# One pass over batches 0 to 3, then one over 4 to 7, in a fused decoder layer

## The chip, the cores and the metric

The kernel runs on one core of one Trainium2 chip. The time is device microseconds (us) of one execution, and the median of several is compared. One execution was also recorded by the hardware profiler, and every time below comes from that record. The engines are PE (TensorE, matrix products), DVE (VectorE), ACT (ScalarE), POOL (GpSimd) and SP (SyncE, which only issues DMAs here). Each runs its own list of instructions in order, and semaphores join the lists.

## The reference

The input is x (8 batches, 128 tokens, 256 features), a context of the same shape and the weights. Three blocks follow each other, each closed by "add x, then layer norm" over the features:

```
h   = rmsnorm(x) * norm_w
Q,K,V = h @ W.T + h @ A.T @ B.T / 16        # 16 heads of 128, low rank 16
Q,K = rope(Q), rope(K)
P   = softmax(Q K.T / sqrt(128) + causal window of 64)
x   = layernorm(x + x + lora_proj(P V, wo, oA, oB))
# recurrence over the tokens, one state (aa, bb, pp) for each batch and channel, v = context
y_t = (e1*aa + e2*v_t) / (e1*bb + e2);  aa, bb, pp = decayed state plus the new token
x   = layernorm(x + y)                       # k of the recurrence is x
gate, up, down = cubic splines through control points, 1024x256, 1024x256, 256x1024
x   = layernorm(x + (silu(x @ gate.T) * (x @ up.T)) @ down.T)
```

All products are made in fp32 quality: each factor is split into a high and a low part in the format of the fast products, and three products are summed (hi hi, hi lo, lo hi; helper `product`, L334).

## The kernel before

**Attention.** A unit is one head for one group of four batches (group 0 is batches 0 to 3, group 1 is 4 to 7). There are 32 units. They come pair of heads by pair of heads: for pair p the slots c = 0, 1 are its two heads for group 0 and c = 2, 3 the same heads for group 1. The first and the last pair are written out, the six between run in a hardware loop. Slot s on PE (L445) makes Q and K of unit s (`project`), the scores of unit s-1, the transposed probabilities of s-2, the output projection of s-3, in slots 1 and 3 V for the pair and group (`values`), and the product of probabilities and V for s-2 (`probs_v`). So a unit passes through four slots, and each engine works on several units at a time.

Beside this, each pair's weights are prepared while the pair before runs: a low-rank product on PE, its sum with the loaded weight on DVE (`sum_weights`, L888), the high part on ACT, the low part on POOL (L1282). One eighth of the spline weights is made in slot 2 of each pair: coefficients on POOL (L1305, L1314), six products on PE (L403, L405), the first piece copied from PSUM to the SBUF tile `made` by ACT, the second laid over it by DVE (L926), high parts by ACT, low parts by DVE from `made` (`low_spline`, L873).

In a slot ACT copies the two halves of Q and of K crosswise (L629, L630), POOL multiplies the crossed copies by the sine (L1276), DVE the straight ones by the cosine (L880) and adds the two (L902). DVE finds the row maximum (L940), ACT exponentiates (L652), DVE inverts the sums (L947), POOL normalises (L1286).

**Banks.** Q, K, V, low-rank and spline products take turns in four PSUM banks (`ring`); PE takes a bank when the one that read it last has counted `blk_free`. The output projection of a pair's two heads is summed in `wo_bank`, and after every pair and group DVE adds it to the SBUF tile `acc` (`add_to_acc`, L911).

**After attention.** Only when the last heads are done is the first layer norm of a group made (DVE sums, POOL the inverse root, L1364), x turned to channels by PE (L532), and the recurrence run: four chunks, chunk n being group n//2 and channels n%2. A chunk is a chain over three engines: ACT copies k, DVE scans the running maximum (L1081), DVE and ACT make the exponents, DVE scans bb and aa (L1113, L1119), POOL makes products with e_old, e_new and the context, DVE inverts the denominator (L1124) and makes y (L1142). PE turns y back (L546), the second norm follows, x is turned again (L554), and `ffn` runs eight blocks for group 0 and eight for group 1. Chunks 0 and 1 run before group 0's blocks, chunks 2 and 3 on DVE, ACT and POOL among them. A block is `gate` and `up` (12 products), tanh on ACT, two DVE steps (L1163, L1167), high part on ACT, low part on POOL (L1422), and `down` (12 products).

## Time and profile before

Three runs took 445.50, 443.20 and 444.92 us (median 444.92). The profiled execution took 443.55 us, its span, from first to last instruction, is 441.8 us. By stage, with how much of it each engine was busy:

| stage, us from the span's start | length | PE | DVE | ACT | POOL | granted PE clock |
|---|---|---|---|---|---|---|
| 0 to 17.9, loads and start | 17.9 | 3.7 | 7.6 | 8.2 | 3.8 | 1.00 |
| 17.9 to 307.5, 32 slots | 289.6 | 278.7 | 253.0 | 206.5 | 181.5 | 0.99 |
| 307.5 to 355.3, last heads, norms, chunks 0 and 1 | 47.8 | 17.1 | 42.3 | 14.6 | 17.3 | 0.69 |
| 355.3 to 399.9, feed-forward of group 0, chunks 2 and 3 | 44.6 | 38.2 | 41.8 | 18.9 | 29.9 | 0.95 |
| 399.9 to 441.8, feed-forward of group 1, end | 41.9 | 34.3 | 20.5 | 9.1 | 12.2 | 0.95 |

Busy times of different stages have different limits, so the table is read row by row. A granted clock of 1.00 is the 2.4 GHz level all the time and 0.50 the 1.2 GHz level.

### The profile page before, as it was taken

The page shows a single profiled execution, that of the slowest core. Times are in us where ns is not written, and L with a number is a line of the kernel's source. Part 1 is how long each engine was busy: PE and PEld are TensorE (multiplying, and loading weights), DVE is VectorE, ACT ScalarE, POOL GpSimd, SP SyncE. Part 2 cuts the span into 40 slices and gives each one's busy share as a digit, 9 for nine tenths or more (in the row PEclk, how much of TensorE's full clock was granted, in tenths as well). Part 3 has the DMA queues.
Part 4 walks back from the last instruction along what each step waited for, and adds up shares of the span by engine and source line. Part 5 has one row for each costly group of instructions (what it writes and reads, how often), then busy time and mean ns, then how long its engine had stood idle before and what let it go on. Part 6 is the DMA issues. An engine that isn't in the chain of part 4 may idle for free. (4 is left out here: it accounts for less than half of the span.)

```text
span 441.8 us, 7994 instructions
## 1 busy us (share of the span) xinstructions
PE 372.0 (84%) x2416; PEld 335.8 (76%) x2416; DVE 365.2 (83%) x556; ACT 257.2 (58%) x638; POOL 244.8 (55%) x202
## 2 busy tenths in 40 slices
PE   0786999999999999999999999999620398969993
PEld 0575989989989889998998988999510277858882
DVE  1679889989889897998898989998699999986434
ACT  4565777767858758667785785776343075213230
POOL 2365667557657647656764745774236339941431
PEclk9999999999999999999999999999885588999998
DMA  8721112103101202110310320000000000000101
GB/s 236 230 71 56 36 53 74 38 0 98 62 0 72 76 12 71 53 36 12 106 42 0 96 64 1 0 1 2 1 0 0 0 1 0 0 2 0 49 0 48
DMA packets 9794, 18.81 MB, mean 43 GB/s; under 512 B 1648, under 2 KB 5616, under 8 KB 9776
## 3 DMA queue, kind: packets, MB, share of 16 engines
q1 hardware_dynamic: 9344, 18.00, 13.3%
q10 hardware_dynamic: 432, 0.59, 0.5%
q8 instruction: 9, 0.15, 0.1%
q14 instruction: 9, 0.07, 0.1%
HBM read 17.53 MB, written 1.05 MB: 42 GB/s over the span
## 5 line engine op out<-in xcount | busy, mean ns | idle before, releaser
L1276 POOL TENSOR_TENSOR turned<-turned,cst 128x512 f32<-128x512 f32 x64 | 84.9, 1343 | 21.1 <-ACT turned L630 20.7
L1286 POOL TENSOR_TENSOR prob<-prob,row_inv 128x512 f32<-128x512 f32 x32 | 33.3, 1042 | 53.3 <-DVE row_inv L947 53.3
L339 PE MATMUL ring<-xt_hi,wqk_hi 128*128 128x512 f32 x128 | 53.8, 420 | 7.7 <-DVE v_now L917 5.8
L652 ACT ACTIVATE prob<-s_bank,neg_max 128x128 f32<-128x128 f32 x128 | 45.2, 370 | 21.9 <-DVE neg_max L940 21.8
L880 DVE TENSOR_TENSOR straight<-ring,cst 128x512 f32<-128x512 f32 x64 | 43.7, 682 | 15.8 <-ACT turned L630 15.6
L340 PE MATMUL ring<-xt_lo,wqk_hi 128*128 128x512 f32 x128 | 51.3, 401 | 0.0
L341 PE MATMUL ring<-xt_hi,wqk_lo 128*128 128x512 f32 x128 | 51.1, 399 | 0.0
L629 ACT ACTIVATE turned<-ring 64x512 f32<-64x512 f32 x64 | 38.1, 595 | 9.8 <-PE ring L341 7.8
L339 PE MATMUL wo_bank<-wo_hi,ot_hi 128*128 128x256 f32 x128 | 39.0, 304 | 3.3 <-DVE ot_lo L873 3.3
L630 ACT ACTIVATE turned<-ring 64x512 f32<-64x512 f32 x64 | 37.8, 591 | 0.8
L339 PE MATMUL ring<-wv_hi,xt_hi 128*128 128x256 f32 x128 | 35.9, 281 | 1.2 <-POOL wv_lo L1282 1.2
L434 PE MATMUL to_bank<-pt,v_now 128*128 128x128 f32 x256 | 35.2, 281 | 1.4 <-ACT pt L674 1.4
L340 PE MATMUL wo_bank<-wo_lo,ot_hi 128*128 128x256 f32 x128 | 36.3, 284 | 0.0
L341 PE MATMUL wo_bank<-wo_hi,ot_lo 128*128 128x256 f32 x128 | 36.3, 284 | 0.0
L1282 POOL TENSOR_TENSOR wqk_lo<-w_sum,wqk_hi 128x512 fp32r<-128x512 f32 x15 | 19.5, 1300 | 30.2 <-ACT wqk_hi L635 24.2
L341 PE MATMUL ring<-wv_hi,xt_lo 128*128 128x256 f32 x128 | 35.9, 280 | 0.0
L340 PE MATMUL ring<-wv_lo,xt_hi 128*128 128x256 f32 x128 | 35.7, 279 | 0.0
L416 PEld LDWEIGHTS s_bank<-k_t,q_t 128*128 128x128 f32 x256 | 33.5, 191 | 2.7
L339 PEld LDWEIGHTS ring<-xt_hi,wqk_hi 128*128 128x128 f32 x128 | 24.6, 193 | 13.5 <-DVE v_now L917 5.7
L434 PEld LDWEIGHTS to_bank<-pt,v_now 128*128 128x128 f32 x256 | 32.6, 195 | 2.6 <-ACT pt L674 1.9
L416 PE MATMUL s_bank<-k_t,q_t 128*128 128x128 f32 x256 | 33.7, 274 | 0.0
L834 ACT ACTIVATE v_now<-ring 128x512 f32<-128x512 f32 x16 | 9.5, 597 | 36.9 <-PE ring L341 36.9
(172 smaller groups left out, 1158.0 us busy)
## 6 DMA issues: line engine op xcount, KB each, us to landing
w_raw<-in_w_qkv_dram SPq DMA_DIRECT2D x8, 768.0 KB, 4.1
lb_raw<-in_lora_b_dram SPq DMA_DIRECT2D x27, 96.0 KB, 2.1
...
v_t<-in_ctx_t_dram SPq DMA_DIRECT2D x1, 1024.0 KB, 11.1
...
```

The source lines that it names most:

```text
L339: pe.matmul(dst, lh, rh, start=first, stop=False, skip_group_check=True)
L340: pe.matmul(dst, lh, rl, start=False, stop=False, skip_group_check=True)
L341: return pe.matmul(dst, ll, rh, start=False, stop=last, skip_group_check=True)
L416: mm = pe.matmul(s_bank[:, T * b:T * b + T], q_t[par][:, b, :], k_t[par][:, b, :], start=False, stop=True, skip_group_check=True)
L434: mm = pe.matmul(to_bank[:, T * b:T * b + T], v_now[g][:, b, DH * hh:DH * hh + DH], pt[:, b, :], start=True, stop=True)
L629: copy(flat[0:64, :], bank[64:128, :], ACT.Copy)
L630: copy(flat[64:128, :], bank[0:64, :], ACT.Copy).then_inc(blk_mid, 1)
L652: ins = copy(prob[par][:, b, :], s_bank[:, T * b:T * b + T], ACT.Exp, bias=neg_max[:, b:b + 1], scale=1.0, accum_out=row_sum[:, b:b + 1])
L880: v.tensor_tensor(straight[m][:, :, :], ring[k % RING][:, :].rearrange("p (b t) -> p b t", b=GB), rope_cos[m].unsqueeze(1).to_broadcast([P ...
L1276: gp.tensor_tensor(turned[m][:, :, :], turned[m][:, :, :], rope_sin[m].unsqueeze(1).to_broadcast([P, GB, T]), ALU.mult).then_inc(turned_re ...
L1282: gp.tensor_tensor(dst, w_sum[:, parity, :], high.bitcast(F32), ALU.subtract).then_inc(w_ready, 1)
L1286: gp.tensor_tensor(prob[par][:, :, :], prob[par][:, :, :], row_inv[:, :].unsqueeze(2).to_broadcast([P, GB, T]), ALU.mult).then_inc(prob_re ...
```

## The change

The units are put in another order. Slots 0 to 15 are all 16 heads for group 0, slots 16 to 31 all 16 heads for group 1, and everything is written out without a loop. Pairs of heads are numbered n = 0 to 15; n of 8 and more are the second pass.

- **Weights.** The weights of a pair are prepared once, in the first pass, with all work of a pair falling on two slots instead of four. High and low parts of a pair lie in one of two tiles (`wset`). SP writes the sets of pairs 0 to 5 to a scratch tensor in HBM (`stash`, 1.5 MB for Q, K and V and 0.5 MB for the output of each pair). In the second pass the sets of pairs 6 and 7 are still there and are used first; POOL issues the loads of the six others (`fetch_qkv`, `fetch_o`). Low-rank products are two of 256 columns for each of four weights.
- **Output projection.** `wo_bank` is summed over all 16 heads; DVE reads it once per group (`add_residual`) and `acc` is gone.
- **Spline weights.** They are made in the second pass, an eighth in each pair's two slots. The second piece is laid over the first in PSUM, and high and low parts are read from there; `made` and its copy are gone, and the bank is held until the low part is done.
- **Second pass.** The sum of K's two parts moves from DVE to POOL (`add_keys`), the copy of V from DVE to ACT. The first norm of group 0, its turns and chunks 0 and 1 are cut into steps that stand at the ends of slots 17 to 30.
- **Around the passes.** At the start the low-rank products stand before the turns of x, and x comes in two loads on ACT's queue. After the last slot y of group 0, its second norm and its feed-forward come first, with the last units, group 1's norm and chunks 2 and 3 placed among the feed-forward blocks of group 0. The feed-forward of group 1 is as before.

```diff
--- before.py
+++ after.py
-UNITS = PAIRS * GROUPS * 2
+PHASE = 2 * PAIRS
+UNITS = GROUPS * PHASE
+STASHED = PAIRS - 2
...
+    for s in range(UNITS):
+        n, odd = s // 2, s % 2
+        order += [("proj", s, 0), ("proj", s, 1)]
+        if s < PHASE:
+            if not odd:
+                if n + 1 < PAIRS:
+                    order += [("lora", WQ, n + 1), ("lora", WK, n + 1)]
+                order += [("v", n, 0), ("lora", WO, n)]
+            else:
+                if n + 1 < PAIRS:
+                    order += [("lora", WV, n + 1)]
+                order += [("v", n, 1)]
+            if s == 3:
+                order += [("x", 1, 0), ("x", 1, 1)]
+        else:
+            p = n - PAIRS
+            if not odd:
+                order += [("spline", p, 0), ("v", n, 0), ("spline", p, 1)]
+            else:
+                order += [("spline", p, 2), ("v", n, 1)]
...
+            def load_qk(n):
+                wait_for(sp, w_summed[WQ], n)
+                wait_for(sp, w_summed[WK], n)
+                sp.dma_start(early[:, 0:1024], w_qkv[n, :, 0:1024]).then_inc(got_raw[WQ], 16)
+
...
+            def stash_qkv(n):
+                for kind in (WQ, WK, WV):
+                    sp.wait_ge(w_ready[kind], n + 1)
+                sp.dma_start(stash[n, :, 0:3072], wset[n % 2][:, 0:6, :].rearrange("p a n -> p (a n)")
+                             .bitcast(F32)).then_inc(stashed_qkv[n % 2], 16)
...
-            def out_project(u, p, c):
-                g, hh = c // 2, c % 2
-                wait_for(pe, ot_ready, u + 1)
-                if hh == 0:
-
-                    wait_for(pe, w_ready, 4 * p + 4)
-                    if not (isinstance(u, int) and u == 0):
-                        wait_for(pe, acc_added, 1 + 4 * p + 2 * g)
+            def out_project(u):
+                n, hh = u // 2, u % 2
+                pe.wait_ge(ot_ready, u + 1)
+                if n < PAIRS:
+                    pe.wait_ge(w_ready[WO], n + 1)
+                elif n > PAIRS + 1:
+                    pe.wait_ge(back_o[n % 2], 16 * ((n - PAIRS) // 2))
+                if u == PHASE:
+                    pe.wait_ge(resid, 2)
+                at = u % PHASE
                 for b in range(GB):
                     o = (ot_hi[:, b, :], ot_lo[:, b, :])
-                    mm = product(wo_bank[b // 2][:, 256 * (b % 2):256 * (b % 2) + 256], o,
-                                 [wo[part][:, hh, :] for part in range(2)], hh == 0 and b % 2 == 0, hh == 1)
+                    wo = [wset[n % 2][:, 2 * WO + part, 256 * hh:256 * hh + 256] for part in range(2)]
+                    mm = product(wo_bank[b // 2][:, 256 * (b % 2):256 * (b % 2) + 256], o, wo,
+                                 at == 0 and b % 2 == 0, at == PHASE - 1)
                 mm.then_inc(wo_full, 1)
...
+            def slot(s):
+                n, odd, p = s // 2, s % 2, s // 2 - PAIRS
+                project(s, 0)
+                project(s, 1)
+                if s > 0:
+                    scores(s - 1)
+                if s > 1:
+                    turn_probs(s - 2)
+                if s >= PHASE:
+                    spline_weights(p, 2 if odd else 0)
+                if s > 2:
+                    out_project(s - 3)
+                if s < PHASE and n + 1 < PAIRS:
+                    if odd:
+                        lora(WV, n + 1)
+                    else:
+                        lora(WQ, n + 1)
+                        lora(WK, n + 1)
+                values(n, odd)
+                if s > 1:
+                    probs_v(s - 2)
+                if not odd:
+                    if s < PHASE:
+                        lora(WO, n)
+                    else:
...
-            def add_to_acc(u, p, g):
-
-                wait_for(dve, wo_full, u + 1)
-
-                wait_for(dve, acc_added, 1 + 4 * p)
-                for j in range(2):
-                    part = acc[:, GB * g + 2 * j:GB * g + 2 * j + 2, :]
-                    v.tensor_tensor(flat3(part), wo_bank[j][:, :], flat3(part), ALU.add).then_inc(acc_added, 1)
-
...
+            def add_residual(g):
+
+                dve.wait_ge(wo_full, PHASE * (g + 1))
+                for j in range(2):
+                    part = flat3(x_raw[:, GB * g + 2 * j:GB * g + 2 * j + 2, :])
+                    v.scalar_tensor_tensor(part, part, 2.0, wo_bank[j][:, :], ALU.mult, ALU.add).then_inc(resid, 1)
...
             def low_spline(p, w):
-                wait_for(dve, fw_hi_ready, 3 * p + w + 1)
-                dst, src = weight_views(w, p, 1)
-                low(dst, src, weight_views(w, p, 0)[0]).then_inc(fw_ready, 1)
+                dve.wait_ge(fw_hi_ready, 3 * p + w + 1)
+                bank = bank_of(("spline", p, w))
+                dst, src = weight_views(w, p, 1, bank)
+                low(dst, src, weight_views(w, p, 0, bank)[0]).then_inc(fw_ready, 1)
...
+            def add_keys(u):
+
+                pool.wait_ge(turned_ready, 2 * u + 2)
+                pool.wait_ge(cos_done, 2 * u + 2)
+                pool.wait_ge(scores_ready, u - 1)
+                gp.tensor_tensor(k_t[u % 2][:, :, :], straight[1][:, :, :], turned[1][:, :, :], ALU.add
+                                 ).then_inc(k_ready, 1)
...
+            def fetch_qkv(n):
+
+                wait_block(pool, "v", n - 2, 1)
+                pool.wait_ge(stashed_qkv[n % 2], 16 * (STASHED // 2))
+                gp.dma_start(wset[n % 2][:, 0:6, :].rearrange("p a n -> p (a n)"),
+                             stash[pair_at(n), :, 0:3072].bitcast(F32R)).then_inc(back_qkv[n % 2], 16)
...
+            def slot(s):
+                n, odd, p = s // 2, s % 2, s // 2 - PAIRS
+                sine(s, 0)
+                sine(s, 1)
+                if s >= PHASE:
+                    add_keys(s)
+                elif odd:
+                    low_weights(WO, n)
+                if s > 0:
+                    normalise(s - 1)
+                if s < PHASE and n + 1 < PAIRS:
+                    if odd:
+                        low_weights(WV, n + 1)
+                    else:
+                        low_weights(WQ, n + 1)
+                        low_weights(WK, n + 1)
+
+                if s == 0:
+                    rms_inverse(1)
+                if s >= PHASE and odd and n + 2 < 2 * PAIRS:
+                    fetch_qkv(n + 2)
+                if not odd and n > PAIRS + 1:
+                    fetch_o(n)
+                if s >= PHASE - 1 and n < 2 * PAIRS - 1 and odd:
+                    make_coef(p + 1)
+                    low_coef(p + 1)
...
```

POOL in one slot of the loop's kind before (slot 1 of a pair and the start of slot 2): the sine of Q and K, the spline coefficients, the normalisation, the low part of the coefficients, then the next slot.

```order
L1276 TENSOR_TENSOR turned<-turned,cst 128x512 x2
L1305 TENSOR_TENSOR coef<-spline_tab,knot_rows 96x512
L1286 TENSOR_TENSOR prob<-prob,row_inv 128x512
L1314 TENSOR_TENSOR coef_lo<-coef,coef_hi 96x512
L1276 TENSOR_TENSOR turned<-turned,cst 128x512 x2
L1286 TENSOR_TENSOR prob<-prob,row_inv 128x512
L1282 TENSOR_TENSOR wo_lo<-w_sum,wo_hi 128x512
```

POOL in slot 25 and the start of slot 26 of the changed kernel; `unit_bufs` holds Q, K, V and the probabilities, `early` the recurrence.

```order
L1334 TENSOR_TENSOR turned<-turned,cst 128x512 x2
L1342 TENSOR_TENSOR unit_bufs<-straight,turned 128x512
L1353 TENSOR_TENSOR unit_bufs<-unit_bufs,row_inv 128x512
L1430 DMA wset<-stash 128x3072
L1370 TENSOR_TENSOR coef<-spline_tab,knot_rows 96x512
L1375 TENSOR_TENSOR coef_lo<-coef,coef_hi 96x512
L1403 TENSOR_TENSOR early<-early 128x4x128
L1408 TENSOR_TENSOR early<-early 128x4x128
L1334 TENSOR_TENSOR turned<-turned,cst 128x512 x2
```

The slot has gained the sum of K (L1342), a load of weights (L1430) and two steps of the recurrence (L1403, L1408), and no low part of a weight stands in it any more.

DVE at the end of the recurrence of group 0 before, from the last inversion to the low part of the turned x.

```order
L1124 RECIPROCAL straight<-turned 128x512
L1142 TENSOR_TENSOR straight<-turned,straight 128x512
L911 TENSOR_TENSOR acc<-wo_bank,acc 128x512 x2
L1148 TENSOR_TENSOR x_raw<-s_bank,x_raw 128x512
L1148 TENSOR_TENSOR x_raw<-to_bank,x_raw 128x512
L1004 BN_STATS stats<-x_raw 128x6 x4
L1007 BN_AGGR mean_var<-stats 128x2 x4
L1004 BN_STATS stats<-acc 128x6 x4
L1007 BN_AGGR mean_var<-stats 128x2 x4
L1017 TENSOR_SCALAR x_raw<-x_raw,mean_var,ln_inv 128x256 x4
L1017 TENSOR_SCALAR x_raw<-acc,mean_var,ln_inv 128x256 x4
L873 TENSOR_TENSOR xt_lo<-s_bank,xt_hi 128x512
```

DVE from the last product of y (the first row, L1138) after the last slot of the changed kernel to the first feed-forward block (L1162).

```order
L1138 TENSOR_TENSOR early<-early 128x512
L1149 TENSOR_TENSOR x_raw<-ring,x_raw 128x512 x2
L1017 BN_STATS stats<-x_raw 128x6 x4
L1020 BN_AGGR mean_var<-stats 128x2 x4
L992 TENSOR_REDUCE neg_max<-s_bank 128x4
L1034 TENSOR_SCALAR x_raw<-x_raw,mean_var,ln_inv 128x256 x4
L941 TENSOR_TENSOR ot_lo<-to_bank,ot_hi 128x512
L941 TENSOR_TENSOR xt_lo<-ring,xt_hi 128x512 x2
L999 RECIPROCAL row_inv<-row_sum 128x4
L941 TENSOR_TENSOR ot_lo<-to_bank,ot_hi 128x512
L1162 SCALAR_TENSOR_TENSOR turned<-straight,ring 128x512
L1166 TENSOR_TENSOR turned<-ring,turned 128x512
```

The norm of group 1 (the rows on `acc`) has left this place, and the maximum, the inversion and the low parts of the last two units have come in.

DVE at the start of group 0's feed-forward before, from the last low part of x to the third block; the scans (L1081) begin chunks 2 and 3.

```order
L873 TENSOR_TENSOR xt_lo<-to_bank,xt_hi 128x512
L1081 SCALAR_TENSOR_TENSOR scan_bufs<-decay_tab,scan_bufs 128x516
L1090 SCALAR_TENSOR_TENSOR v_now<-scan_bufs,decay 128x512
L1107 TENSOR_SCALAR scan_bufs<-v_now 128x4x128
L1099 SCALAR_TENSOR_TENSOR q_t<-scan_bufs,sm 128x512
L1163 SCALAR_TENSOR_TENSOR prob<-v_now,ring 128x512
L1167 TENSOR_TENSOR prob<-ring,prob 128x512
L1081 SCALAR_TENSOR_TENSOR acc<-decay_tab,w_sum 128x516
```

DVE of the changed kernel there, from the second block (L1162, L1166) to the scans (L1088).

```order
L1162 SCALAR_TENSOR_TENSOR turned<-straight,ring 128x512
L1166 TENSOR_TENSOR turned<-ring,turned 128x512
L1078 MEMSET unit_bufs 128x4
L1080 MEMSET unit_bufs 128x4 x3
L1034 TENSOR_SCALAR x_raw<-x_raw,mean_var,ln_inv 128x256 x4
L1162 SCALAR_TENSOR_TENSOR turned<-straight,ring 128x512
L1166 TENSOR_TENSOR turned<-ring,turned 128x512
L1088 SCALAR_TENSOR_TENSOR early<-decay_tab,early 128x516
L1099 SCALAR_TENSOR_TENSOR early<-early,decay 128x4x128
L1088 SCALAR_TENSOR_TENSOR unit_bufs<-decay_tab,unit_bufs 128x516
```

The first scan has moved from before the first block to behind the third, and a step on each chunk (L1107) is gone.

## Rows read from the trace of the kernel before

**Rows 1.** Stages: stretch, length, busy time of each engine (instructions), PE clock, DMA.
```profile
0.00:17.90 17.90, 3.71 (x16) 3.27 (x17) 7.60 (x10) 8.23 (x17) 3.84 (x8) 1.00 0.92 277
17.90:307.50 289.60, 278.71 (x1900) 254.90 (x1901) 253.02 (x383) 206.48 (x542) 181.54 (x144) 0.99 0.14 44
307.50:355.30 47.80, 17.11 (x103) 15.10 (x102) 42.25 (x69) 14.59 (x31) 17.25 (x16) 0.69 0.00 0
355.30:399.90 44.60, 38.16 (x210) 32.88 (x208) 41.80 (x49) 18.91 (x34) 29.91 (x21) 0.95 0.00 1
399.90:441.80 41.90, 34.34 (x192) 29.66 (x192) 20.52 (x45) 9.05 (x16) 12.24 (x13) 0.95 0.08 26
```

**Rows 2.** Waits of PE, whole span: total us, times, longest.
```profile
PE s_bank L546 <- DVE straight L1142: 22.3, 2, 20.3
PE s_bank L554 <- DVE x_raw L1017: 7.3, 2, 5.4
```

**Rows 3.** Timeline of PE in two slots of the loop: start, duration, line, operation.
```profile
108.01 0.48 PE L339 MATMUL ring<-xt_hi,wqk_hi 128*128 128x512 f32 x1
...
112.36 0.36 PE L339 MATMUL wo_bank<-wo_hi,ot_hi 128*128 128x256 f32 x1
...
113.87 0.40 PE L370 MATMUL ring<-la,lb 96*128 96x256 f32 x2
114.11 0.39 PE L403 MATMUL ring<-coef_hi,phi 96*128 96x512 f32 x1
...
115.03 1.06 PE L434 MATMUL to_bank<-pt,v_now 128*128 128x128 f32 x8
115.85 0.48 PE L403 MATMUL ring<-coef_hi,phi 96*128 96x512 f32 x1
...
122.62 0.28 PE L339 MATMUL ring<-wv_hi,xt_hi 128*128 128x256 f32 x1
...
125.43 0.56 PE L354 MATMUL ring<-lb,la 96*128 96x128 f32 x4
```

**Rows 4.** Timeline of SP: the same load in two turns of the loop.
```profile
99.48 0.33 SPq L274 DMA_DIRECT2D w_raw<-in_w_qkv_dram  x1
...
135.79 0.33 SPq L274 DMA_DIRECT2D w_raw<-in_w_qkv_dram  x1
```

**Rows 5.** Groups of POOL: count, busy us, mean ns, idle before.
```profile
L1276 POOL TENSOR_TENSOR turned<-turned,cst 128x512 f32<-128x512 f32 x64 | 84.9, 1343 | 21.1 <-ACT turned L630 20.7
L1286 POOL TENSOR_TENSOR prob<-prob,row_inv 128x512 f32<-128x512 f32 x32 | 33.3, 1042 | 53.3 <-DVE row_inv L947 53.3
L1305 POOL TENSOR_TENSOR coef<-spline_tab,knot_rows 96x512 f32<-96x512 f32 x8 | 14.0, 1750 | 0.0
```

**Rows 6.** Timeline of DVE: the same three instructions in two pairs.
```profile
119.91 4.25 DVE L873 TENSOR_TENSOR fw_lo<-made,fw_hi 128x256 f32 x3
...
300.88 1.29 DVE L873 TENSOR_TENSOR fw_lo<-made,fw_hi 128x256 fp32r<-128x256 f32 x3
```

**Rows 7.** Timeline of DVE behind attention, from y of chunk 1 to chunk 2.
```profile
343.78 0.69 DVE L1142 TENSOR_TENSOR straight<-turned,straight 128x512 f32<-128x512 f32 x1 [0.30 <-POOL turned L1403]
344.39 1.28 DVE L911 TENSOR_TENSOR acc<-wo_bank,acc 128x512 f32<-128x512 f32 x2
...
348.86 1.37 DVE L1004 BATCH_NORM_STATS2 stats<-acc 128x6 f32<-128x256 f32 x4
...
352.07 1.38 DVE L1017 TENSOR_SCALAR x_raw<-acc,mean_var,ln_inv 128x256 f32<-128x256 f32 x4 [0.28 <-POOL ln_inv L1364]
...
355.34 1.23 DVE L1081 TENSOR_TENSOR_SCAN scan_bufs<-decay_tab,scan_bufs 128x516 f32<-128x516 f32 x1 [0.16 <-ACT scan_bufs L780]
```

**Rows 8.** Group of DVE, columns as in group 5.
```profile
L1124 DVE RECIPROCAL straight<-turned 128x512 f32<-128x512 f32 x4 | 13.4, 3350 | 0.1
```

**Rows 9.** DMA issues: operation, count, KB each, median us from issue to landing.
```profile
w_raw<-in_w_qkv_dram SPq DMA_DIRECT2D x8, 768.0 KB, 4.1
...
v_t<-in_ctx_t_dram SPq DMA_DIRECT2D x1, 1024.0 KB, 11.1
```

1819 lines of the change are left out of this document (937 added, 882 removed).

## The prediction, before the change was run

> **What bounds the kernel now.** I read the stages first [rows 1]. In the 32 slots PE is busy 278.7 of 289.6 us at the full clock: this stretch is made of PE work, and only fewer products or smaller gaps shorten it. In the 47.8 us behind it PE is busy 17.1 and DVE 42.3: DVE, ACT and POOL hand chunks 0 and 1 to each other. Then comes the feed-forward of group 0 with DVE busy 41.8 of 44.6, since chunks 2 and 3 run among the blocks there; that of group 1 is the blocks alone. PE's waits [rows 2] confirm the second stage: 20.3 us for y and 5.4 for x of the second norm. So the reader is to see one stretch bound by PE, one by a chain, one by DVE, and the change moves work out of the chain into the first.
>
> **Price of a slot.** The timeline of PE [rows 3] splits into pieces, each from one row's start to the next: projections, mask, scores and transposes 4.35 (108.01 to 112.36), output projection 1.51 (to 113.87), one low-rank bank of two 256-column products 0.24, two spline banks 0.92 (to 115.03), product with V 0.82 (to 115.85), V of a pair and group 2.81 (122.62 to 125.43). What every unit needs is 4.35 + 1.51 + 0.82 = 6.68. A pair before is four units (26.7), two V (5.6), three spline banks (1.4) and low-rank products (est. 1.3): 35.0, and the loop's period is 36.3 [rows 4], so PE waits 1.3 a pair.
>
> **The sum, against the profiled span of 441.8 us** (the run took 443.55, so 1.75 lie outside; the median of the runs is 444.92, 1.4 more).
>
> 1. *Start, −2.* 17.9 us go before the first slot [rows 1]. The low-rank products stand now before the turns of x, and x is split in two loads on another queue, so both sides of the first projection come earlier. I can price neither order exactly: at worst the queues change places and it costs 4, at best 4 are won; I take −2.
>
> 2. *Slots, −6.* A pair of the first pass is 2 × 6.68 + 2.81 + 4 × 0.24 = 17.1; one of the second 2 × 6.68 + 2.81 + 1.38 = 17.6. Eight of each are 277.4, against 8 × 35.0 = 280: −2.6. The work hardly shrinks, since each weight was prepared once before too. The waits of 8 × 1.3 = 10.4 go if no new one comes. In the first pass all work on weights falls on two slots of 17.1 us. DVE has there four cosines, four sums, two each of maxima, copies of V and low parts, and four weight sums: 18 steps of about 0.69 [rows 7], 12.4, and a low-rank low part; it fits. In the second pass the tight engine is POOL: per slot two sines 2.69, the sum of K by the same price 1.34, the normalisation 1.04, half of the coefficients and their low part at most 1.75 [rows 5], and in the nine slots 22 to 30 also 12 recurrence steps at 1.34, 1.8 a slot. That is 8.6 before the loads that it issues, against PE's 8.8. DVE has less in this pass (the sums of K and weights and the copies of V are gone, some 5 us a slot remain), but its two inversions of chunk 0 and 1 take 3.35 each [rows 8]; they stand last in slots 27 and 30, where the cosine of the next slot waits behind them, and that is the DVE part of the waits. PE will wait there at times; I take +6 for the pass, two thirds of a us in each of nine slots, and 0.9 for the turns of x for chunks 0 and 1, now among the slots. −2.6 − 10.4 + 6 + 0.9 = −6.1. Bounds: −12 with no waits at all, +18 of rival B.
>
> What the loads add is a wait: POOL waits until V of the pair in the odd slot has been made before it issues a load into that pair's tile. Behind it on POOL stand the coefficients of the next pair, the recurrence steps and the next sine, and PE waits for the latter one slot later. By PE's pieces V is done some 8 us into the slot; POOL comes to the load after sine, sum and normalisation, 5.1 of work that starts when the projections, some 3 of the 4.35, are done: both about 8, so I cost the wait at nothing. A load of 1.5 MB must land in some 18 us. The nearest rows give 4.1 us for 768 KB and 11.1 for 1 MB [rows 9]: 8.2 to 16.6 for 1.5 MB, hidden either way; no row shows a load that POOL issues. All transfers of a second-pass pair, 2 MB in 17.6 us, are 119 GB/s, and in the first pass 2 MB of writes and some 1.2 MB of loads are 187; at the start 277 were moved [rows 1].
>
> 3. *From the last slot to the first feed-forward block, −31.* 47.8 go. What is left is the end of the chain: the copies of the unit before 1.6 (two steps of 0.69 and a handover), y of chunk 1 0.7, and then what took 344.47 to 355.34 = 10.9 us before [rows 7], less group 1's part, its sum into acc 1.28, its statistics and aggregates 1.57, its norm 1.38 with the wait of 0.28: 6.4 remain. New in that place are the last two units: a maximum 0.7, est. 1.5 of exponents that stand on ACT ahead of x's copies, and 4.5 for PE's work queued before the first block (normalisation 1.04, an output projection 1.51, a product 0.82, two copies). One more for PE at the lower clock: this gap had a mean of 0.69 [rows 1]. 16.4, so −31.4. Bounds: −34 if the last units lie wholly beside the norm, −26 if all of it is in line.
>
> 4. *Feed-forward of group 0, +11.* Before, the first scan of chunk 2 started with the first block (355.34) and the stage ended 44.6 later, with DVE busy nearly all the time. Now the scan stands on DVE behind three blocks, and it needs x of group 1 turned and copied: on PE four gates and ups, one down, the last output projection and the turns. A block is 34.3/8 = 4.3 of PE in the undisturbed stage [rows 1], two thirds of it gate and up (twice the columns): 4 × 2.9 + 1.4 + 1.5 + 0.9 + a copy of 0.7 = 16. So scan 2 starts 16 us after the first block instead of with it. Behind it stand five blocks instead of eight, 3 × 2 × 0.69 = 4.1 less, and two DVE steps (L1107) are gone, est. −1. 16 − 4.1 − 1 = +10.9; I take +10.8. This is the price for the hole: chunks 2 and 3 start later against the blocks. Bounds: +3 if PE's blocks keep filling the time and DVE is quicker without its neighbours, +16 if nothing behind the scan gets shorter.
>
> 5. *Feed-forward of group 1 and end, 0*: written as before, 41.9.
>
> 441.8 − 2 − 6.1 − 31.4 + 10.8 = 413.1; with 1.75 outside 414.9; with 1.4 to the median 416.
>
> **Rule and row on the shared port.** Three low parts of spline weights took DVE 4.25 us beside POOL's sine and 1.29 in a pair without it [rows 6]: about 1 us lost per step. The changed kernel reads these parts from PSUM, which would save some 3 us of DVE a pair, hidden behind PE's 17.6. It puts more pairs of the same sort side by side, though: the sum of K on POOL, and recurrence steps on both. The Trainium skill, in "SBUF — State Buffer", Who interferes with whom, states it as an exclusive lock: a DVE operation with two SBUF inputs and a POOL operation that reads SBUF shut each other out for the whole instruction. The trace agrees with its 4.25 against 1.29. By that rule POOL's 8.6 us a slot are a lower bound, which makes rival B dearer than a sum of lone durations would.
>
> **Rivals.**
> B, *POOL paces the second pass.* In slots 22 to 30 POOL has 8.6 us of its own; two recurrence steps a slot that each lose 1 us against DVE and an issue of a load would make 10.8 instead of 8.8, 9 × 2 = 18 us: 416 + 18 = 434. For it: sine and normalisation stand behind recurrence steps in POOL's list, and rows 6. Against: POOL was busy only 181.5 of 289.6 before, and K has one slot of slack.
> C, *the parts pack better.* The feed-forward of group 0 costs +3 and the second pass has no waits: 416 − 7.8 − 6 = 402. For it: DVE there loses three blocks and two steps, and its scans took 1.2 to 2.2 us for the same work beside POOL. Against: the chain of a chunk has waits that no load explains.
> D, *slower: loads of weights arrive late.* Six loads, each with 18 us. From 18 us on each us more is six us of PE; at 25 us it is 6 × 7 = 42: 458. For it: POOL issues them while it is the fullest engine, and no row prices that. Against: rows 9. The Trainium skill, "SBUF — State Buffer", SBUF: two separate sides, says that descriptors of a DMA issued from POOL are written by POOL itself and wait while DVE holds the port; no run here shows such a load. That rule would bring D about, if DVE's steps fill POOL's gaps.
> E, *no net gain*: B and the worst bounds of 3 and 4 together, 445.
>
> **How the numbers follow.** A 0.62 (416; with the smaller of its bounds 408 to 428), B 0.18, C 0.12, D 0.05, E 0.03. The range of 399 to 436 leaves out D, E, a third of B's spread and a quarter of C's, under 2 in 10. Half a per cent, 2.2 us, is what a measurement can tell from no change. Faster: A, B and C, 0.92; same 0.03; slower 0.05.
>
> **What would show it.** The first projection at about 16 us; pairs of 17.1 us in the first pass and 17.6 in the second; waits of PE for POOL's sum of K or probabilities in slots 22 to 30 only, 6 us in all (18 would be B); some 16 us with PE below the full clock from the last slot to the first block; 55 us from the first block of group 0 to the first of group 1, with the first scan of chunk 2 some 16 us in; loads from the stash that land in under 17 us. A pair of the first pass above 19 us, or PE waiting for a stash load, would make the forecast wrong; so would a feed-forward of group 0 as long as before, on the other side.

## The result

The changed kernel took 432.5 us (median of four runs, 431.1 to 433.1) against 444.87 of the kernel before (four runs, 443.2 to 445.5): a ratio of 0.9723, 95% interval 0.9687 to 0.9759. It is 12.4 us faster, where 29 were forecast. The profiled execution took 432.8 us with a span of 431.0.

The stages of the changed kernel, in the columns of [rows 1] (busy time of PE, of its weight loads, of DVE, ACT and POOL, then the granted PE clock, the busy share of the DMA engines and their GB/s); the 32 slots are split into slots 0 to 3, 4 to 21, and 22 to 31.

```profile
0.00:18.63 18.63, 4.16 (x14) 2.86 (x15) 8.40 (x12) 8.94 (x18) 6.40 (x10) 1.00 0.84 268
18.63:57.70 39.07, 32.35 (x184) 28.30 (x184) 27.29 (x40) 23.51 (x62) 24.71 (x21) 0.96 0.46 171
57.70:212.90 155.20, 155.20 (x1094) 143.89 (x1091) 116.68 (x204) 113.75 (x301) 115.52 (x94) 1.00 0.37 127
212.90:311.50 98.60, 90.78 (x606) 81.35 (x604) 72.92 (x102) 73.39 (x188) 84.25 (x70) 1.00 0.34 109
311.50:328.86 17.36, 12.01 (x77) 11.30 (x75) 8.81 (x22) 5.58 (x16) 3.85 (x5) 0.80 0.00 1
328.86:387.00 58.14, 44.42 (x232) 37.67 (x230) 45.69 (x65) 21.09 (x37) 32.29 (x24) 0.87 0.00 1
387.00:431.00 44.00, 36.81 (x192) 31.54 (x192) 20.54 (x45) 9.07 (x16) 12.22 (x13) 0.89 0.07 25
```

Against the forecast's own steps:

| stage, us | before | forecast | after | missed by |
|---|---|---|---|---|
| start | 17.9 | 15.9 | 18.6 | 2.7 |
| 32 slots | 289.6 | 283.5 | 292.9 | 9.4 |
| last slot to first block | 47.8 | 16.4 | 17.4 | 1.0 |
| feed-forward, group 0 | 44.6 | 55.4 | 58.1 | 2.7 |
| feed-forward, group 1 | 41.9 | 41.9 | 44.0 | 2.1 |
| span | 441.8 | 413.1 | 431.0 | 17.9 |

The hole closed by 30.4 us, nearly as forecast. PE's work in the slots is 32.35 + 155.20 + 90.78 = 278.3 us, which is the forecast's 277.4 and 0.9. Undisturbed pairs took 17.11 us in the first pass (slots of 8.88 and 8.23) and 17.59 in the second (9.11 and 8.48), where 17.1 and 17.6 were forecast. What is missing is idle time of PE: in the second row 39.07 − 32.35 = 6.7, in the fourth 98.60 − 90.78 = 7.8, and none at all in the 155 us between. PE's waits over the whole span, columns as in [rows 2], say for whom:

```profile
PE ring L403 <- POOL la L1496: 9.8, 1, 9.8
PE s_bank L360 <- POOL inner_lo L1442: 5.8, 1, 5.8
...
PE ring L360 <- DVE straight L947: 4.0, 1, 4.0
PE ring L450 <- POOL coef_lo L1375: 3.6, 4, 1.5
PE ring L360 <- DVE fw_lo L941: 3.3, 4, 1.8
```

The two waits of 20.3 and 5.4 [rows 2] are gone. 9.8 is the start, where PE waits for the low part of the low-rank factor; 4.0 is one wait in slot 2 for a cosine; 3.6 and 3.3 stand in slots 23 to 31, for the spline coefficients and for banks that the spline's low parts hold; 5.8 is a block of group 0's feed-forward.

The timelines show what stands in front of each. DVE, ACT and POOL come to the end of a slot's list when PE is already in the next slot. DVE, at the start, at the end of slot 1 (PE is in slot 2) and at the end of slot 26:

```profile
10.66 1.89 DVE L964 SCALAR_TENSOR_TENSOR early<-ring,early 128x512 f32<-128x512 f32 x3 [5.26 <-PE ring L403]
12.46 3.17 DVE L1040 TENSOR_SCALAR unit_bufs<-x_raw,rms_inv 128x256 f32<-128x256 f32 x4
...
39.62 4.05 DVE L1040 TENSOR_SCALAR early<-x_raw,rms_inv 128x256 f32<-128x256 f32 x4
43.59 0.68 DVE L947 TENSOR_TENSOR straight<-ring,cst 128x512 f32<-128x512 f32 x1
...
264.76 2.25 DVE L1099 SCALAR_TENSOR_TENSOR early<-early,decay 128x512 f32<-128x512 f32 x1
266.93 1.68 DVE L1109 SCALAR_TENSOR_TENSOR early<-early,sm 128x512 f32<-128x512 f32 x1
```

POOL, at the start and at the end of slot 22:

```profile
7.42 2.35 POOL L1496 TENSOR_TENSOR la<-unit_bufs,la 32x1024 fp32r<-32x1024 f32 x1 [6.59 <-ACT la L875]
9.86 0.19 POOL L1361 TENSOR_SCALAR mean_sq<-sum_sq 128x4 f32<-128x4 f32 x1
10.14 1.02 POOL L1364 TENSOR_TENSOR rms_inv<-mean_sq,half 128x4 f32<-128x4 f32 x1
...
226.73 1.18 POOL L1398 TENSOR_TENSOR early<-early,v_t 128x512 f32<-128x512 f32 x1 [4.11 <-ACT early L743]
```

ACT, behind slot 22:

```profile
225.34 0.63 ACT L741 ACTIVATE early<-early 128x512 f32<-128x512 f32 x1 [2.52 <-DVE early L1099]
...
226.66 0.60 ACT L664 ACTIVATE turned<-ring 64x512 f32<-64x512 f32 x1
```

PE, at the first projection, in slot 2 and at the first block of group 1:

```profile
18.63 0.76 PE L360 MATMUL ring<-xt_hi,wset 128*128 128x512 f32 x1 [1.61 <-issue]
19.19 0.63 PE L361 MATMUL ring<-xt_lo,wset 128*128 128x512 f32 x1
...
44.42 0.55 PE L360 MATMUL ring<-wset,xt_hi 128*128 128x256 f32 x1 [4.04 <-DVE straight L947]
...
387.00 0.79 PE L360 MATMUL ring<-xt_hi,fw_hi 128*128 128x512 f32 x1 [1.42 <-DVE xt_lo L941]
387.59 0.63 PE L361 MATMUL ring<-xt_lo,fw_hi 128*128 128x512 f32 x1
```

At the start PE's low-rank products wait for the low part on POOL, which ends at 9.77; behind them DVE makes three weight sums (10.66) and only then the norm of x (12.46), whose inverse root is done at 11.16. The first projection comes at 18.63. The four norm steps of group 1's x stand from 39.62 to 43.59 ahead of the cosine for which PE waits until 44.42. ACT stands at an exponent (225.34) while the copies of the next Q (226.66) are queued behind it. And PE's first products at 18.63 and 387.00, both behind idle time, take 0.63 us where others of their size take 0.40.

The loads of the second pass, in the columns of [rows 9]:

```profile
wset<-stash POOLq DMA_DIRECT2D x6, 1536.0 KB, 7.9
...
wset<-stash POOLq DMA_DIRECT2D x6, 512.0 KB, 4.3
```

7.9 us against the 18 that were there, and no wait of PE names a load: rival D is out.

### The profile page after: what moved, and what is told of

Same layout as the page of the kernel before. It is cut to its first block, busy times and chain, and to the rows that moved or that the text cites. A ratio compares the mean times of both kernels' runs of the same rounds, so it can differ in the third digit from the quotient of the medians.

```text
span 431.0 us, 7173 instructions
## 1 busy us (share of the span) xinstructions
PE 375.7 (87%) x2384; PEld 336.9 (78%) x2384; DVE 300.3 (70%) x490; ACT 255.3 (59%) x634; POOL 279.2 (65%) x234
## 2 busy tenths in 40 slices
DMA packets 13860, 43.33 MB, mean 101 GB/s; under 512 B 1600, under 2 KB 5568, under 8 KB 12288
## 4 chain that ended last, share of the span: by engine, by line
PE 58%; DVE 11%; POOL 9%; issue 8%; ACT 4%; POOLq 0%; DVEq 0%; ACTq 0%
PE ring L360 10%; PE ring L362 10%; PE ring L361 10%; PE to_bank L478 5%; PE s_bank L461 4%; PE wo_bank L360 3%; PE wo_bank L361 3%; PE wo_bank L362 3%; PE to_bank L470 2%; DVE straight L947 2%; PE ring L403 1%; POOL unit_bufs L1353 1%; POOL coef L1370 1%; PE s_bank L458 1%; DVE stats L1017 1%
## 5 line engine op out<-in xcount | busy, mean ns | idle before, releaser
L1334 POOL TENSOR_TENSOR turned<-turned,cst 128x512 f32<-128x512 f32 x64 | 83.8, 1320 | 29.3 <-ACT turned L665 28.6
L360 PE MATMUL ring<-xt_hi,wset 128*128 128x512 f32 x128 | 53.2, 415 | 3.9 <-issue 1.6
L362 PE MATMUL ring<-xt_hi,wset 128*128 128x512 f32 x128 | 51.5, 403 | 0.0
L361 PE MATMUL ring<-xt_lo,wset 128*128 128x512 f32 x128 | 51.4, 402 | 0.0
L957 DVE TENSOR_TENSOR unit_bufs<-straight,turned 128x512 f32<-128x512 f32 x48 | 48.3, 1009 | 2.6 <-POOL turned L1334 2.6
L686 ACT ACTIVATE unit_bufs<-s_bank,neg_max 128x128 f32<-128x128 f32 x128 | 45.3, 372 | 7.7 <-DVE neg_max L992 7.7
L664 ACT ACTIVATE turned<-ring 64x512 f32<-64x512 f32 x64 | 38.2, 596 | 15.6 <-PE ring L362 14.7
L1348 POOL TENSOR_TENSOR wset<-early,wset 128x512 fp32r<-128x512 f32 x31 | 43.8, 1423 | 3.4 <-ACT wset L678 3.4
L360 PE MATMUL ring<-wset,xt_hi 128*128 128x256 f32 x128 | 36.8, 287 | 7.4 <-DVE straight L947 4.0
L941 DVE TENSOR_TENSOR ot_lo<-to_bank,ot_hi 128x512 fp32r<-128x512 f32 x32 | 22.1, 692 | 25.3 <-ACT ot_hi L700 24.9
L360 PE MATMUL wo_bank<-wset,ot_hi 128*128 128x256 f32 x128 | 37.9, 296 | 0.0
L361 PE MATMUL wo_bank<-wset,ot_hi 128*128 128x256 f32 x128 | 36.6, 286 | 0.0
L362 PE MATMUL wo_bank<-wset,ot_lo 128*128 128x256 f32 x128 | 36.5, 285 | 0.0
L362 PE MATMUL ring<-wset,xt_lo 128*128 128x256 f32 x128 | 36.4, 284 | 0.0
L361 PE MATMUL ring<-wset,xt_hi 128*128 128x256 f32 x128 | 36.3, 284 | 0.0
L461 PE MATMUL s_bank<-unit_bufs 128*128 128x128 f32 x256 | 34.5, 279 | 0.0
```

The lines of the kernel that those rows point to most:

```text
L360: pe.matmul(dst, lh, rh, start=first, stop=False, skip_group_check=True)
L361: pe.matmul(dst, lh, rl, start=False, stop=False, skip_group_check=True)
L362: return pe.matmul(dst, ll, rh, start=False, stop=last, skip_group_check=True)
L461: mm = pe.matmul(s_bank[:, T * b:T * b + T], q_t[u % 2][:, b, :], k_t[u % 2][:, b, :], start=False, stop=True, skip_group_check=True)
L664: copy(flat[0:64, :], bank[64:128, :], ACT.Copy)
L686: ins = copy(prob[u % 2][:, b, :], s_bank[:, T * b:T * b + T], ACT.Exp, bias=neg_max[:, b:b + 1], scale=1.0, accum_out=row_sum[:, b:b + 1])
```

## The experiments

Every run is compared with the kernel before on the same chip; the change itself has 0.9723. The runs come from four chips, so the ratios compare better than the medians. Two of them leave out three quarters of a recurrence and only measure what it costs. Where a run touches one stage, its stage time tells more than its total.

| run | median, us | ratio to before, 95% interval |
|---|---|---|
| norm steps spread | 428.95 | 0.9654, 0.9602 to 0.9705 |
| recurrence of group 0 a quarter | 423.12 | 0.9534, 0.9478 to 0.9589 |
| sum of K on DVE | 432.8 | 0.9744, 0.9692 to 0.9796 |
| second scan early | 431.78 | 0.9707, 0.9651 to 0.9762 |
| context product later | 431.85 | 0.9714, 0.9687 to 0.9740 |
| low-rank low part on DVE | 431.56 | 0.9711, 0.9685 to 0.9738 |
| PE kept busy | 428.0 | 0.9625, 0.9597 to 0.9652 |
| all edits | 422.03 | 0.9495, 0.9470 to 0.9519 |
| exponents later | 430.85 | 0.9709, 0.9667 to 0.9750 |
| gap a slot earlier | 429.9 | 0.9673, 0.9634 to 0.9713 |
| all edits, second version | 417.32 | 0.9380, 0.9344 to 0.9416 |
| inversion in halves | 417.24 | 0.9376, 0.9355 to 0.9398 |
| chunks 2 and 3 a quarter | 419.04 | 0.9426, 0.9404 to 0.9448 |

**The first slots: norm steps spread.**

```diff
-                if s == 1:
-                    x_over_rms(1)
+                if s in (1, 3, 5, 7):
+                    x_over_rms(1, [s // 2])
```

> The four norm steps of group 1's x stand one each at the ends of slots 1, 3, 5 and 7 instead of all four at the end of slot 1, and the turns of that x move from slot 3 to slot 9. Theory: in the changed kernel the four steps hold DVE for 4.0 us ahead of slot 2's cosine, and PE waits exactly 4.04 us for it (in slot 2, which took 14.8 us); spread, each hides in the slack of its slot, the first four slots lose 4 us and the time falls to about 428.5 us. Rival: DVE has too little slack in the first pass (some 15 of 17.1 us a pair), so the steps delay the slots that they move to, and the time stays at 432.5 with the waits spread out.

The first two rows of slots in its stages:

```profile
18.71:53.00 34.29, 30.38 (x176) 26.16 (x176) 24.30 (x34) 22.21 (x59) 22.91 (x19) 1.00 0.50 183
53.00:210.36 157.36, 156.32 (x1102) 144.85 (x1100) 129.97 (x211) 114.81 (x302) 119.07 (x96) 1.00 0.38 128
```

Slots 0 to 3 lost 4.8 us, of which 0.9 is PE's work on the turns of x, moved to slot 9; slots 4 to 21 gained 2.2. So the theory holds, with 1.3 us paid back in slot 12, ahead of which x's low part (moved to slot 10) now stands on DVE among the decay tables of slots 9 and 11. That makes 2.6 us net. In the second version with all edits, where the low part stands in slot 7, slot 12 pays nothing back, and slots 2, 3, 6 and 7 together are 3.9 us shorter than in the change.

**The start: low-rank low part on DVE.**

```diff
+            low(la[64:96, :], la_raw[64:96, :], la[64:96, :]).then_inc(la_ready, 1)
...
-            gp.tensor_tensor(la[64:96, :], la_raw[64:96, :], la[64:96, :].bitcast(F32), ALU.subtract
```

> At the start the low part of the low-rank factor is made by DVE, idle until then, instead of by POOL (2.35 us there). Theory: the first projection comes late (18.6 us, where 15.9 was forecast) because POOL makes this low part ahead of the inverse root of x and DVE then has three weight sums ahead of the norm of x; with the low part out of POOL's way both chains start 1.0 to 1.4 us earlier, and the first projection comes at about 17.3. Rival: the loads of the start set it (the 16 queues are 84% busy there), so it stays at 18.6.

```profile
0.00:17.55 17.55, 4.16 (x14) 2.86 (x15) 9.62 (x13) 8.92 (x18) 4.05 (x9) 1.00 0.93 285
```

The first projection came at 17.55, 1.1 us earlier, as the theory had it. Half of the theory fails, though: POOL's inverse root started at 9.70 instead of 9.86, since it waits for ACT's sum of squares, so the low part had hardly held it up. What came earlier is the low-rank product (8.75 instead of 9.83) and with it the sums and the norm on DVE. These 1.1 us are the order of the work and not the loads; of the rest of the 2.7 that the start missed, no run shows the cause. In the runs without this edit the first projection stood at 18.06 to 19.07, in the four with it at 17.26 to 17.64. In the total it is hardly seen: slots 0 to 3 vary between 38.6 and 39.9 us over the runs in which nothing in them was changed.

**PE's pace behind a gap: PE kept busy.**

```diff
+                        if g == 0 and dc == 0 and j < GB - 1:
+                            keep_busy(wo_bank[0], 1)
...
+            keep_busy(wo_bank[0], 3)
             x_to_features(0)
+            keep_busy(wo_bank[0], 3)
...
+            keep_busy(claim("gate", IB), 14)
             x2_to_features(1)
+            keep_busy(claim("gate", IB), 4)
```

> Products of no use (on the mask tile, overwritten later) fill PE's idle time in two places: nine among and behind the turns of x before the first projection, and 14 and 4 in the gap of 7.5 us ahead of the feed-forward of group 1, of 0.23 us each at the full clock. Theory: PE comes out of these gaps at the 1.2 GHz level and stays there for 4.9 and 5.2 us, with products of 0.63 us that otherwise take 0.40; kept busy it comes out at 2.4 GHz, the first two projections take 2.8 instead of 5.3 us and the feed-forward of group 1 is 2 us shorter: 4 us in all, 428.5. Rival: the first stretch is paced by the weights behind the first slot and the second by DVE and ACT, so the faster clock is lost in waits: 432 within 1.

PE at the same two places (the first projection, the first block of group 1), and the feed-forward of group 1 as a stage:

```profile
18.87 0.47 PE L360 MATMUL ring<-xt_hi,wset 128*128 128x512 f32 x1 [0.70 <-issue]
19.18 0.40 PE L361 MATMUL ring<-xt_lo,wset 128*128 128x512 f32 x1
...
385.67 0.50 PE L360 MATMUL ring<-xt_hi,fw_hi 128*128 128x512 f32 x1 [0.65 <-DVE xt_lo L953]
386.00 0.39 PE L361 MATMUL ring<-xt_lo,fw_hi 128*128 128x512 f32 x1
...
385.67:427.20 41.53, 34.33 (x192) 29.65 (x192) 20.51 (x45) 9.05 (x16) 12.23 (x13) 0.96 0.08 26
```

0.63 became 0.40 in both places. Group 1's feed-forward fell from 44.0 to 41.5 us, slots 0 to 3 from 39.1 to 37.9 (slot 0 lost 2.4 and slots 2 and 3 gave 1.2 back), and the time fell by 4.5. This accounts for the 2.1 us by which group 1's feed-forward missed; in the runs that left this place alone the stage took 42.9 to 44.0 us.

**Slots 22 to 31.** Five runs ask what holds them. First, the same places and waits with a quarter of the work in every step of the recurrence but the last:

```diff
+            def cut(n, t):
+                return t[:, 0:1, :] if n < 2 else t
...
-                gp.tensor_tensor(bb[n][:, :, 0:T], e_old[n], bb[n][:, :, 0:T], ALU.mult).then_inc(den_old_ready, 1)
+                gp.tensor_tensor(cut(n, bb[n][:, :, 0:T]), cut(n, e_old[n]), cut(n, bb[n][:, :, 0:T]), ALU.mult).then_inc(den_old_ready, 1)
```

> The recurrence of group 0 (chunks 0 and 1, placed among slots 21 to 31) is made for one batch of four only, all steps but the last product of y; places, waits and handovers stay as they are, and the rest of the recurrence of group 0 is left out. Theory: the 7.8 us that PE waits in slots 22 to 31 come from the time that these steps take on DVE, ACT and POOL, so they fall to under 2 us, the ten slots from 89.5 to about 83 us, and the whole to about 426. Rival: they come from the order in the queues, where POOL or ACT stands at a step whose partner is late; then over 5 us of waits stay and the time is above 430.

```profile
212.92:302.44 89.52, 89.11 (x607) 81.30 (x604) 58.18 (x103) 68.45 (x188) 74.81 (x71) 1.00 0.38 120
```

The stretch fell from 98.6 to 89.5, and PE's idle time in it from 7.8 to 0.4: the waits come from the steps of the recurrence. The run shortens each step and lightens three engines at once (DVE by 14.7 us, POOL by 9.4, ACT by 4.9), so it does not say which of the two counts. On which engine?

```diff
-                if s < PHASE:
-                    add_rotated(s, 1)
...
+                add_rotated(s, 1)
...
-                if s >= PHASE:
-                    add_keys(s)
```

> In the second pass the sum of K's two parts is made by DVE again, as in the first pass, and POOL loses 1.6 us a slot. Theory (POOL sets the pace of slots 22 to 31, rival B of the prediction): PE's waits for the low part of the spline coefficients (3.6 us) vanish, and the time falls by 3 to 4 us to about 429. Rival: DVE becomes the late one in its place, its low parts of the spline weights hold the PSUM banks longer (3.3 us of waits now, more then), and the time stays within 1 us of 432.5 or rises by up to 3.

```profile
212.55:311.10 98.55, 90.81 (x607) 81.38 (x605) 77.04 (x111) 73.20 (x188) 68.94 (x60) 1.00 0.34 109
```

POOL's busy time fell from 84.3 to 68.9, DVE's rose from 72.9 to 77.0, and the stretch stayed at 98.55. No slot of it changed by more than 0.06 us, and PE waited as long for the same two steps (3.5 and 3.4 us), so DVE did not take over as the limit either. POOL's load does not set the pace; rival B's mechanism is out. Nor does the place of POOL's product (chunk 1's moves from slot 26 to 27 likewise):

```diff
-                if s == 22:
+                if s == 23:
                     make_add_v(0)
```

> POOL makes the product of the exponents with the context at the end of slot 23 (and 27), one slot behind the scan, the gap and the exponents that it needs, instead of in the same slot 22 (26). No work is added or taken. Theory: scan (DVE), gap (DVE), two exponents (ACT) and the product (POOL) stood in the end of one slot; POOL waited 4.1 us for them in slot 22 with the next sine queued behind, and that is what made the spline coefficients and banks late in slots 23 and 24. Then PE's waits in slots 22 to 31 fall from 7.8 to about 4 us and the time to about 428. Rival: the waits are the load of POOL and DVE in those slots, in whatever order; then the stretch from slot 22 to the end stays within 1 us of 98.6.

POOL's waits in that run between 212 and 312 us:

```profile
POOL turned L1334 <- ACT turned L665: 8.1, 5, 5.3
```

98.55 again, as the rival had it. The 4.1 us that POOL had waited for the exponents became a wait of 5.3 for ACT's copies: my theory had looked at the wrong engine. With ACT's exponents moved behind the copies, and POOL's product with them:

```diff
-                if s == 22:
+                if s == 23:
                     exp_add_k(0)
-                if s == 23:
                     exp_keep(0)
```

> ACT makes the exponents of the new part at the end of slot 23 (and 27) instead of 22 (26), with POOL's product behind them there too; no work is added or taken. Two runs have left the stretch from slot 22 to the end at 98.6 us: POOL relieved of the sum of K, and POOL's product moved alone. Theory: ACT is the engine that stands; it waited 2.5 and 2.8 us for DVE's gap in slots 22 and 26 with the crosswise copies of the next Q and K queued behind it, and cosine, sine, maximum, normalisation and spline coefficients of slots 23 and 27 all came late by that. Then slots 23, 24, 27 and 28 lose about 4 of their 8 us over the others, the stretch takes about 94.5 and the time is about 428. Rival: DVE's own steps (two gaps of 2.3 and 1.7 us in slot 26, an inversion of 3.3 in slots 27 and 30) hold it whatever ACT does, and the stretch stays above 97.5.

```profile
212.98:310.03 97.05, 90.60 (x607) 81.40 (x605) 70.97 (x102) 73.33 (x188) 85.56 (x70) 1.00 0.34 111
```

It was 97.05: slots 23, 24 and 27 lost 0.9, 1.0 and 1.1 us, and slots 28 and 30 gave 0.3 and 1.1 back. The forecast of the theory (94.5) and that of the rival (above 97.5) both missed; the place of the exponents in ACT's queue is worth 1.6 us. With chunk 0 as in this run, and the state gap of chunk 1 a slot earlier on DVE:

```diff
                 if s == 25:
                     scan_top(1)
+                    make_state_gap(1)
                 if s == 26:
-                    make_state_gap(1)
                     make_out_gap(1)
```

> For chunk 0 as in the run with the later exponents; for chunk 1 the state gap moves on DVE from slot 26 to the end of slot 25, right behind its scan, so that ACT's exponents in slot 26 find it done and DVE has one gap less in slot 26. Theory (a wait inside ACT's queue, and two DVE steps in one slot): both slots 27 and 28 come back near 8.5 to 9.5 us, and the stretch from slot 22 to the end takes 92 to 94.5. Rival as in that run: above 97.5.

```profile
213.35:309.62 96.27, 90.34 (x607) 81.31 (x605) 73.44 (x102) 73.32 (x188) 84.84 (x70) 1.00 0.35 112
```

96.27, above the 92 to 94.5 that the theory wanted. 2.3 of the 9.1 us that the short steps won are explained by single places. What holds the other 6.8 stays open: the run with a quarter shows that the recurrence's steps are the cause, and no run shows one engine that is. One rival was not tested, that DVE and POOL lengthen each other's steps on the port that they share (below): DVE's scan, 1.23 us at 223.29 of the change, took 2.69 at 253.32.

**Group 0's feed-forward: second scan early, chunks 2 and 3 a quarter.**

```diff
-            gate_up(3)
             x1_to_channels(1, 0)
             x1_to_channels(1, 1)
+            gate_up(3)
...
+            norm_inverse(2)
             inner_low(0)
-            norm_inverse(2)
```

> In the feed-forward of group 0 the turns of group 1's x stand on PE before the fourth gate and up instead of behind it, and POOL makes the inverse root of the norm before the low part of the first block. Theory: the stage (58.1 us) is set by the chain of chunks 2 and 3, which starts with the first scan of chunk 2, 15.4 us behind the first block; both edits bring it about 3 us earlier, and stage and time shorten by 2 to 3 us to about 430. Rival: PE's blocks and DVE's steps for them set the stage, so an earlier scan only waits elsewhere: 432.5 within 0.7.

```profile
330.04:386.35 56.31, 43.19 (x230) 36.34 (x230) 46.54 (x65) 21.16 (x37) 32.15 (x24) 0.89 0.00 1
```

The stage lost 1.8 us with no work taken out. The total lies inside the change's interval, so only the stage says it.

```diff
+            def cut(n, t):
+                return t[:, 0:1, :] if n > 1 else t
...
-                gp.tensor_tensor(bb[n][:, :, 0:T], e_old[n], bb[n][:, :, 0:T], ALU.mult).then_inc(den_old_ready, 1)
+                gp.tensor_tensor(cut(n, bb[n][:, :, 0:T]), cut(n, e_old[n]), cut(n, bb[n][:, :, 0:T]), ALU.mult).then_inc(den_old_ready, 1)
```

> The changed kernel with the recurrence of group 1 (chunks 2 and 3, among the feed-forward blocks of group 0) made for one batch of four, all steps but the last product of y; the rest of that recurrence is left out. Theory: the feed-forward of group 0 (58.1 us, where the forecast had 55.4) is the chain of scans, exponents and products over DVE, ACT and POOL behind the first scan, not the sum of DVE's work (45.7 of 58.1 busy): with steps a quarter as long it shrinks by over 10 us, to 42 to 48, towards PE's 44.4 of busy time. Rival: PE's blocks and DVE's steps for the blocks set most of it, and the stage stays above 52.

```profile
329.46:374.12 44.66, 39.26 (x231) 34.32 (x230) 29.34 (x65) 15.97 (x37) 18.96 (x24) 0.96 0.00 1
```

58.1 became 44.7: chunks 2 and 3 set the stage, by 13 us over what the blocks need with them a quarter as long. Whether it is the length of their chain or the load that it puts on DVE (45.7 to 29.3 us) and POOL (32.3 to 19.0), this run cannot say. The trace of the change says more. POOL, in the middle of the stage:

```profile
352.79 2.14 POOL L1442 TENSOR_TENSOR ot_lo<-turned,ot_hi 128x512 fp32r<-128x512 f32 x1 [3.28 <-ACT ot_hi L788]
354.89 2.13 POOL L1398 TENSOR_TENSOR unit_bufs<-unit_bufs,v_t 128x512 f32<-128x512 f32 x1
...
358.23 2.11 POOL L1403 TENSOR_TENSOR early<-early 128x512 f32<-128x512 f32 x1
...
362.36 1.18 POOL L1413 TENSOR_TENSOR early<-early 128x512 f32<-128x512 f32 x1
...
364.76 1.26 POOL L1442 TENSOR_TENSOR inner_lo<-turned,inner_hi 128x512 fp32r<-128x512 f32 x1
```

From 352.79 to 375.47 POOL is busy 22.4 of 22.7 us and DVE 21.3, PE only 16.3. The low part for which PE waits 5.8 us (364.76) stands in POOL's list behind seven other steps. The same kind of product takes 1.2 us or 2.1 here, and DVE's scan 1.23 (352.62) or 2.12 (357.24). So for 22.7 us two lists are full, and 11.0 of DVE's 12.4 idle us lie before the first scan of chunk 2 (5.4) or behind this stretch (5.6). With the scan early this stretch of POOL began 22.1 us behind the first block instead of 23.9, and in both runs 34.2 us passed from there to the first block of group 1.

**Together.** Five edits in one kernel (norm steps, scan, context product, low part, busy PE):

> The edits of the runs with the spread norm steps, the earlier scan, the later context product, the low-rank low part on DVE and the busy PE together. Theory: they act in different stages, so their stage times add: first slots -4.8 with +2.2 behind them, start -1.3, clock -4, slots 22 to 31 -4, feed-forward of group 0 -1.8: some 14 us, 418, about what was forecast for the change itself. Rival: what is won in one stage is paid back in the next (the norm steps have shown 2.2 us of that): 422 to 425.

422.0, the low end of the rival's range. The stages add to within about 1 us of what their own runs had; slots 22 to 31 give nothing (98.57), as in the run with the later product, and the norm steps pay back 2.2. Then a version with slots 22 to 31 as in the run with the earlier gap, the norm steps at the ends of slots 1 to 4, and nine more products of no use ahead of the last transposes:

> All edits that helped, with the steps of chunks 0 and 1 placed as in the run with the earlier gap, the norm steps of group 1's x at the ends of slots 1 to 4 with the turns in slot 6 (clear of the decay tables in slots 9 and 11), and nine more products of no use in PE's gap ahead of the last unit's transposes. Theory: 422.0 of the run with all edits, less 4 to 6 for slots 22 to 31, 1.3 for slot 12, 1 for the clock ahead of the feed-forward: 414 to 416. Rival: slots 22 to 31 give nothing again, 420.

417.3 us, 0.9380 of the kernel before (0.9344 to 0.9416): between the theory and the rival, and the best version but for the next, which is the same within its interval. The stage from the last slot to the first block fell from 17.4 to 15.5. Last, one long step of DVE cut in two:

```diff
-                if s == 27:
-                    invert_den(0)
+                if s in (26, 27):
+                    invert_den(0, (s - 26,))
```

> The kernel with all edits (second version); DVE's inversion of chunk 0's denominator is made in two halves at the ends of slots 26 and 27 instead of whole at the end of 27. Theory: what is left over in slots 23 to 30 is one long DVE step at a slot's end, here the 3.3 us inversion ahead of the cosine of slot 28, which took 13.1 us; halves of 1.7 fit the slack, slot 28 comes down to about 10.5, slot 27 stays, and the time falls by 2 to 2.5 us from 417.3 to about 415. Rival: the half moved to slot 26 delays slot 27 by as much as slot 28 gains: no change within 0.7.

Slot 28 lost 2.9 us (13.05 to 10.16) and slot 27 gained 1.6 (10.06 to 11.69); the whole stretch lost 0.9 (97.44 to 96.54), and the time stayed (417.24). The rival is nearer: over half of the delay moved along with the step.

## Why the prediction was wrong

It had the direction, the place and the size of the main gain right, and overshot by 17.9 us of span. The step that failed is the second, the slots. By its own steps:

1. *Start, −2.* It was +0.7. The step said that both sides of the first projection come earlier. They stand earlier on PE's list, but PE waited for POOL's low part until 9.83, and DVE made the sums ahead of the norm. The run with the low part on DVE won 1.1 of it; the rest is open.
2. *Slots, −6.1.* They were +3.3, and this is the step that failed most. PE's work came out as summed. The sentence that failed is "the waits of 8 × 1.3 = 10.4 go if no new one comes". The trace of before has 10.9 us of idle PE in its slots, but I took the loop's 1.3 for all eight pairs, when about half of it lies in the first pair (the first row below, 44.3 us with PE busy 39.2). There PE waits 3.8 us once for a low part of the low-rank weights and 1.2 for one of V's; the six pairs of the loop (the second row) have 5.8 together. The changed kernel's waits do vanish from slot 4 to 21 (155.20 of 155.20 busy), and slots 0 to 3 still hold 6.7, of which I had forecast none: 4.0 are the norm of group 1's x on DVE, a step that I had not priced at all. Before, its four steps took 1.14 us (the third row), with POOL idle until 22.19; now they take 4.05, three of them beside products of POOL. In the second pass I forecast 6 and found 7.8; the size was nearly right, the reason was not. I named POOL, by a sum of its load; taking 15 us of load from POOL changed nothing.

```profile
17.90:62.20 44.30, 39.18 (x233) 34.11 (x233) 35.93 (x51) 29.85 (x81) 27.15 (x22) 0.96 0.16 45
62.20:280.10 217.90, 212.14 (x1480) 195.40 (x1478) 191.81 (x293) 155.41 (x404) 136.68 (x108) 1.00 0.16 49
...
21.13 1.14 DVE L1023 TENSOR_SCALAR acc<-x_raw,rms_inv 128x256 f32<-128x256 f32 x4 [3.31 <-POOL rms_inv L1329]
```

3. *Last slot to first block, −31.4.* It was −30.4. Right as a sum; no run tests the terms of its list one by one.
4. *Feed-forward of group 0, +10.8.* It was +13.5. The first scan of chunk 2 came 344.25 − 328.86 = 15.4 us behind the first block, where 16 was forecast. Behind it I took three blocks and two steps off DVE's busy time, 39.5 us; it took 387.00 − 344.25 = 42.7. The term that was too small is the work behind the scan, by 3.2 us. DVE's list alone did not hold it: for 22.7 us POOL's was as full, and steps of both took up to 1.0 us longer than elsewhere. The sum of DVE's busy time had neither. That chunks 2 and 3 are what holds the stage is shown by the run with a quarter of them; how much of the 3.2 us is POOL's list and how much the longer steps is not.
5. *Feed-forward of group 1, 0.* It was +2.1, because PE came out of a gap slow: the granted clock of that stage was 0.95 before [rows 1] and is 0.89 now. The run with PE kept busy gave 2.5 back.

Rival B's 434 is near the measured 432.5 by chance: its mechanism is out, and the missing time lies mostly at the start and at the end. Rival C's condition (+3 in the feed-forward) failed on chunks 2 and 3, D on loads of 7.9 us.

On the shared port the trace of after agrees in the main with what the prediction cited. The state gap (L1099) takes 0.75 us alone (224.56 in the trace) and 2.25 in slot 26 (264.76), while a product of POOL of 1.20 us runs from 265.25. The Trainium skill, "SBUF — State Buffer", Who interferes with whom, calls it a lock held for the whole instruction; the product's 1.20 and its own 0.75 make 1.95, near the measured 2.25, though by the trace DVE's step had begun half a us before the product. The norm steps of group 1's x lengthen likewise, though each reads one tensor only and the prediction's rule speaks of two inputs: 0.34 us for the one behind POOL's products (43.33), 1.26 to 1.35 for the three beside them. So of the 4.05 us of DVE for which PE waited in slot 2, an estimated 2.9 (4.05 less the 1.14 of before) are waiting for POOL. I had weighed this rule for the second pass alone. The Trainium skill's warning on DMAs issued from POOL, that DVE's two-port modes keep POOL from writing the descriptors (SBUF: two separate sides), did not show here: 1.5 MB landed in 7.9 us beside a busy DVE; whether DVE was in such a mode then, the trace does not tell.
